# Softmax's division moved into the attention loop, with its outputs kept in SBUF, in a transformer layer with routed experts

**Profiler page.** One profiled execution on the slowest core, in us unless ns is written; L12 is line 12 of the kernel. 1 busy time (PEld: TensorE's weight loads), 2 busy tenths in 40 slices (PEclk: granted clock), 3 DMA queues, 4 the chain that ended last, 5 costly groups with the idle time before them and its releaser, 6 DMA issues. The chain is left out here.

```text
span 1310.3 us, 19843 instructions
## 1 busy us (share of the span) xinstructions
PE 1037.5 (79%) x5066; PEld 751.5 (57%) x5067; DVE 652.7 (50%) x1262; ACT 523.4 (40%) x971; POOL 459.1 (35%) x387
## 2 busy tenths in 40 slices
PE   6999699999999997267705987999999999997000
PEld 5777455555555553155503865878778778885000
DVE  3333365565656660265694433444344444444677
ACT  2121014545555454133421423565555565553111
POOL 4000101121111212000044776376764676422774
PEclk9999859999999999587956998999999999999555
DMA  8333562665646543634064978577765676532886
GB/s 308 123 115 119 152 139 84 183 157 165 180 144 183 158 134 100 203 101 118 25 264 176 344 274 321 183 248 251 276 218 202 247 269 243 193 112 94 242 293 220
DMA packets 97603, 247.65 MB, mean 189 GB/s; under 512 B 13264, under 2 KB 13776, under 8 KB 93328
## 3 DMA queue, kind: packets, MB, share of 16 engines
q1 hardware_dynamic: 81696, 161.60, 38.8%
q0 software_dynamic: 15856, 85.47, 18.5%
HBM read 144.92 MB, written 101.97 MB: 188 GB/s over the span
## 5 line engine op out<-in xcount | busy, mean ns | idle before, releaser
L1111 POOL TENSOR_TENSOR expert_w_lo<-w_raw,expert_w_hi 128x3072 fp32r<-128x3072 f32 x31 | 211.2, 6814 | 158.5 <-ACT expert_w_hi L1187 158.4
L443 DVE TENSOR_REDUCE mx<-ps_s 128x1 f32<-128x512 f32 (+3 forms) x384 | 196.6, 553 | 123.5 <-PE ps_s L462 94.7
L402 ACT ACTIVATE probs<-ps_st 128x512 f32<-128x512 f32 (+1 forms) x320 | 156.4, 551 | 163.6 <-PE ps_st L482 163.5
L105 PE MATMUL ps_gu<-expert_w_hi,xT_hi 128*128 (+1 forms) x384 | 153.0, 399 | 5.7 <-POOL expert_w_lo L1111 2.2
L375 POOL TENSOR_SCALAR_AFFINE_SELECT probs<-probs 128x256 f32<-128x256 f32 x128 | 51.2, 406 | 299.5 <-ACT probs L402 297.7
L1264 DVE TENSOR_SCALAR gu<-ps_gu 128x512 f32<-128x512 f32 x96 | 66.3, 691 | 176.1 <-PE ps_gu L105 176.1
L462 PE MATMUL ps_s<-ks,qs 96*128 96x512 f32 (+3 forms) x384 | 142.6, 396 | 14.1 <-DVE mx L435 12.9
L105 PE MATMUL ps_gu<-expert_w_hi,xT_lo 128*128 (+1 forms) x384 | 151.7, 395 | 0.0
L105 PE MATMUL ps_gu<-expert_w_lo,xT_hi 128*128 (+1 forms) x384 | 150.8, 393 | 0.0
L503 PE MATMUL ps_o<-probs,vs 128*64 128x512 f32 (+3 forms) x768 | 146.6, 503 | 0.0
L482 PE MATMUL ps_st<-qs,ks 97*128 97x512 f32 (+3 forms) x384 | 137.1, 395 | 1.3 <-ACT probs L402 1.3
(11 more groups left out here) (190 smaller groups left out, 1809.7 us busy)
## 6 DMA issues: line engine op xcount, KB each, us to landing
w_raw<-in_weights_dram POOLq DMA_DIRECT2D x30, 1536.0 KB, 7.0
xs<-zeros SPq DMA_DIRECT2D x32, 784.0 KB
xt<-xs SPq DMA_DIRECT2D x98, 256.0 KB, 2.8
ys<-y SPq DMA_DIRECT2D x96, 256.0 KB, 2.2
qs<-q_hi SPq DMA_DIRECT2D x64, 128.0 KB, 3.2
ks<-k_hi SPq DMA_DIRECT2D x64, 128.0 KB, 3.4
w_raw<-in_weights_dram SPq DMA_DIRECT2D x3, 1536.0 KB, 16.7
ys<-zeros_e POOLq DMA_DIRECT2D x9, 512.0 KB, 7.4
```

The costliest lines, as they stand in the source:

```text
L105: mm = pe.matmul(out, l, r, start=(first and n == 0), stop=(last and n == len(pairs) - 1))
L402: act.activation(probs[x][k % 3][:, lo:lo + n], ps_st[u % 3][:, 0:n], ACT.Exp).then_inc(exp_done, 1)
L443: dve.tensor_reduce(out, ps_s[n % 3][:, 0:w], AX.X, ALU.max).then_inc(s_taken, 1)
L1111: pool.tensor_tensor(w_lo[:, slot[q]], w_raw[q % RAW][:], f32(w_hi[:, slot[q]]), ALU.subtract).then_inc(w_low, 1)
```

**Old kernel.**

| | before |
|---|---|
| time, median of three runs | 1311.18 us (1309.2 to 1312.98) |
| time of the profiled execution | 1311.88 us |
| its span | 1310.3 us |
| TensorE busy | 1037.5 us (79%) |
| VectorE busy | 652.7 us (50%) |
| ScalarE busy | 523.4 us (40%) |
| GpSimd busy | 459.1 us (35%) |
| mean granted TensorE clock | 0.895 of full |

**Task.**

```python
def attn(x, w_qkv, w_out):                       # x: (2, 1024, 512), 16 heads of 32
    qkv = (x @ w_qkv).reshape(b, s, 3, HEADS, HEAD_DIM)
    q, k, v = qkv[:, :, 0], qkv[:, :, 1], qkv[:, :, 2]
    scores = einsum('bqhd,bkhd->bhqk', q / sqrt(HEAD_DIM), k)
    p = softmax(where(causal, scores, -1e10), axis=-1)
    return einsum('bhqk,bkhd->bqhd', p, v).reshape(b, s, 512) @ w_out
x = layernorm(x + attn(x, w_qkv, w_out))
logits = x @ router_w.T                          # 32 experts, the top 4 of each token
out = layernorm(x + routed_experts(x, logits) + shared_expert(x))
```

**Change tried.**

- In `attend`, two DMAs per output tile (`shift`) bring the denominators, which stand on the 32 rows beside each head's outputs, onto the rows of the outputs. VectorE takes the reciprocal of the 96x512 tile (`invert`), inside the stream of the row maxima after the ninth piece of a head, and GpSimd multiplies (`scale`). The quotient goes by DMA to a tile in SBUF: for the first batch a staging tile, for the second the place of the first batch's V.
- GpSimd splits the first batch's outputs and the output and router weights into high and low parts during `attend`; it splits the second batch's in `mix`. The last pair is inverted and scaled in `mix`.
- `mix` has no trip through DRAM. It is written out over the 16 token tiles in place of a loop over two batches, and works on the layer-norm tile in place, without ScalarE's copy of it.
- The identity matrix of `attend` is kept, and the block that made a second one is gone. `Kept` and V are allocated on the other side of SBUF.

```diff
+class Kept:
...
+        self.stage = m.sb("a_stage", [P, 2, S])
+        self.second = v_all[:, 0].rearrange("p k h d -> p (k h d)").rearrange("p (c t) -> p c t", t=S)
+        self.a_hi = m.sb("a_hi", [P, DC, S], F32R)
+        self.a_lo = m.sb("a_lo", [P, DC, S], F32R)
+        self.w_hi = m.sb("wo_hi", [P, DC, D], F32R)
+        self.w_lo = m.sb("wo_lo", [P, DC, D], F32R)
+        self.r_raw = m.sb("rw_raw", [P, DC, E])
+        self.r_hi = m.sb("rw_hi", [P, DC, P], F32R)
+        self.r_lo = m.sb("rw_lo", [P, DC, P], F32R)
...
+        self.o = [[m.sb(f"o{p}{g}", [P, 512]) for g in range(2)] for p in range(2)]
+        self.rd = [m.sb(f"rd{g}", [96, 512]) for g in range(2)]
...
+    def place(self, m, g):
+        return 2 * m + (1 if g == 1 else 2)
+    def rows_of(self, m, x, g):
+        at, cols = ((2 * m + x) % (P // HD)) * HD, slice(g * 512, (g + 1) * 512)
+        c = 2 * m // (P // HD)
+        return (self.stage[at:at + HD, c % 2, cols] if c < DC else self.second[at:at + HD, c - DC, cols])
+    def store(self, sp, m, g):
+        sp.wait_ge(self.scaled, self.place(m, g))
+        for x in range(2):
+            sp.dma_start(self.rows_of(m, x, g), self.o[m % 2][g][2 * x * HD:(2 * x + 1) * HD, :]).then_inc(self.o_out[m % 2][g], 16)
+    def invert(self, dve, m, g):
+        dve.wait_ge(self.den_in[g], 32 * (m + 1))
+        dve.reciprocal(self.rd[g][:], self.rd[g][:]).then_inc(self.inverted, 1)
+    def scale(self, pool, m, g):
+        o = self.o[m % 2][g][0:3 * HD, :]
+        pool.wait_ge(self.inverted, self.place(m, g))
+        pool.tensor_tensor(o, o, self.rd[g][:], ALU.mult).then_inc(self.scaled, 1)
...
+            def shift(m, g):
+                sp.wait_ge(o_done, kept.place(m, g))
+                if m > 0:
+                    sp.wait_ge(kept.scaled, kept.place(m - 1, g))
+                for x in range(2):
+                    sp.dma_start(kept.rd[g][2 * x * HD:(2 * x + 1) * HD, :],
+                                 o_sb[m % 2][g][(2 * x + 1) * HD:(2 * x + 2) * HD, :]).then_inc(kept.den_in[g], 16)
             def store(m, g):
-                p, cols = m % 2, slice(g * 512, (g + 1) * 512)
-                sp.wait_ge(o_done, 2 * m + (1 if g == 1 else 2))
-                for x in range(2):
-                    i = 2 * m + x
-                    sp.dma_start(attn_T[i * HD:(i + 1) * HD, cols], o_sb[p][g][x * W:x * W + HD, :]).then_inc(o_out[p][g], 16)
-                    sp.dma_start(den[i:i + 1, cols], o_sb[p][g][x * W + HD:x * W + HD + 1, :]).then_inc(o_out[p][g], 16)
+                if m == 0:
+                    sp.wait_ge(w_low, 1)
+                if 4 <= m < 8:
+                    sp.wait_ge(a_split, 2 * kept.place(m // 2 - 2, g))
+                if m == 8:
+                    sp.wait_ge(v_done, 16)
+                kept.store(sp, m, g)
...
                 if m + 1 < NP2:
                     send_row(2 * m + 2)
                 if m > 0:
-                    store(m - 1, 1)
+                    shift(m - 1, 1)
                 zero(2 * m, 0)
                 if m > 0:
-                    store(m - 1, 0)
+                    shift(m - 1, 0)
                 if m + 1 < NP2:
                     send_row(2 * m + 3)
+                if m > 0:
+                    store(m - 1, 1)
                 if 0 < m and 2 * m + RING - 2 < NH:
                     for x in range(2):
                         load(2 * m + RING - 2 + x)
+                if m > 0:
+                    store(m - 1, 0)
                 zero(2 * m + 1, 1)
...
+            def weights():
+                pool.wait_ge(w_in, 32)
+                pool.tensor_copy(kept.w_hi[:], w_raw).then_inc(w_high, 1)
+                pool.tensor_copy(kept.r_hi[:, :, 0:E], kept.r_raw[:]).then_inc(w_high, 1)
+                pool.wait_ge(w_high, 2)
+                pool.tensor_tensor(kept.w_lo[:], w_raw, f32(kept.w_hi[:]), ALU.subtract).then_inc(w_low, 1)
+                pool.tensor_tensor(kept.r_lo[:, :, 0:E], kept.r_raw[:], f32(kept.r_hi[:, :, 0:E]), ALU.subtract).then_inc(w_low, 1)
+            def split(c, g):
+                cols, n = slice(g * 512, (g + 1) * 512), 2 * kept.place(c, g)
+                for p in range(2):
+                    pool.wait_ge(o_out[p][g], 32 * (c + 1))
+                pool.tensor_copy(kept.a_hi[:, c, cols], kept.stage[:, c % 2, cols]).then_inc(a_split, 1)
+                pool.wait_ge(a_split, n - 1)
+                pool.tensor_tensor(kept.a_lo[:, c, cols], kept.stage[:, c % 2, cols], f32(kept.a_hi[:, c, cols]),
+                                   ALU.subtract).then_inc(a_split, 1)
             values(0)
             values(1)
             for m in range(NP2):
-                for k in range(2, NC_):
-                    masks(m, k)
-                    if k == 2 and 1 <= m and m + 1 < NP2:
-                        values(m + 1)
+                masks(m, 2)
+                if 1 <= m and m + 1 < NP2:
+                    values(m + 1)
+                if m in (3, 5, 7, 9):
+                    split((m - 3) // 2, 1)
+                masks(m, 3)
+                if m > 0:
+                    kept.scale(pool, m - 1, 1)
+                masks(m, 4)
+                if m in (3, 5, 7, 9):
+                    split((m - 3) // 2, 0)
+                masks(m, 5)
+                if m > 0:
+                    kept.scale(pool, m - 1, 0)
+                if m == 0:
+                    weights()
...
                     dve.tensor_reduce(out, ps_s[n % 3][:, 0:w], AX.X, ALU.max).then_inc(s_taken, 1)
+                    if n == 8 and i >= 5:
+                        kept.invert(dve, (i - 5) // 2, i % 2)
                 dve.wait_ge(s_taken, NP_ * (i + 1))
                 if i >= 2:
                     dve.wait_ge(row_done, i - 1)
                 dve.tensor_tensor(mx[p][:, 4:8], mx[p][:, 4:8], mx2[p][:, 4:8], ALU.max).then_inc(max_done, 1)
+            for m, g in ((NP2 - 3, 0), (NP2 - 2, 1), (NP2 - 2, 0)):
+                kept.invert(dve, m, g)
...
 def mix(...)
-            sp.dma_start(den_sb[:], compact(den)).then_inc(den_in, 16)
...
-                    sp.dma_start(compact(rden), den_sb[:]).then_inc(den_out, 16)
-                    sp.dma_start(w_raw[:], w_out.rearrange("(c p) n -> p c n", p=P)).then_inc(w_in, 16)
...
-                    sp.dma_start(a_rd[s][:, c, :], heads.rearrange("h (o t) -> h o t", o=1).to_broadcast([H // DC, HD, G])).then_inc(a_in[s], 16)
...
+                sp.dma_start(x1_all[:, g * TG:(g + 1) * TG, :],
+                             x[g * G:(g + 1) * G, :].rearrange("(t p) d -> p t d", p=P)).then_inc(x_in[g], 16)
+            for g in (1, 0):
+                kept.store(sp, LAST, g)
...
+            for g in (1, 0):
+                kept.scale(pool, LAST, g)
+            for s in range(2):
...
+                for c in range(DC):
+                    pool.tensor_copy(a_hi[1][:, c, cols], kept.second[:, c, cols]).then_inc(a_high, 1)
+                    pool.wait_ge(a_high, DC * s + c + 1)
+                    pool.tensor_tensor(a_lo[1][:, c, cols], kept.second[:, c, cols], f32(a_hi[1][:, c, cols]),
+                                       ALU.subtract).then_inc(a_low, 1)
...
-                act.activation(x1_all[:, bass.ds(n, 1), :], x1[:, t % 4:t % 4 + 1], ACT.Copy).then_inc(kept, 1)
...
-            with dve.Fori(0, B) as b:
-                divide(b, SUB * b, 0)
-                low(SUB * b, 0)
...
+            for g in (1, 0):
+                kept.invert(dve, LAST, g)
+            for n in range(NT):
+                norm(n)
...
-            pe.wait_ge(w_low, 2)
...
-            with pe.Fori(0, B) as b:
...
+            for n in range(NT + LAG):
+                if n < NT:
+                    out_project(n)
+                if n >= LAG + TG and (n - LAG) % TG == 0:
+                    route((n - LAG) // TG - 1)
+                if n >= LAG:
+                    turn(n - LAG)
+                if n >= LAG + TG and (n - LAG) % TG == 1:
+                    back((n - LAG) // TG - 1)
+            route(NG - 1)
+            back(NG - 1)
```

More of the change, by code:

```diff
@@ L76, with __init__ @@
 class Mem:
-    def __init__(self, nc, ctx):
-        self.nc, self.ctx = nc, ctx
+    def __init__(self, nc, ctx, side=None):
+        self.nc, self.ctx, self.side = nc, ctx, side
     def sb(self, name, shape, dt=F32):
-        return self.ctx.enter_context(self.nc.sbuf_tensor(name, shape, dt))
+        return self.ctx.enter_context(self.nc.sbuf_tensor(name, shape, dt, side=self.side))
     def ps(self, name, shape, dt=F32):
@@ L238, in _, with __init__, attend @@
                         mm.then_inc(made, 1)
-def attend(nc, q_hi, q_lo, k_hi, k_lo, v_all, attn_T, den, xs_zero):
+class Kept:
+    def __init__(self, m, v_all):
+        self.stage = m.sb("a_stage", [P, 2, S])
[9 more added lines that the diff above has]
+        self.rd = [m.sb(f"rd{g}", [96, 512]) for g in range(2)]
+        self.o_done = m.sem("o_done")
+        self.den_in = [m.sem(f"den_in{g}") for g in range(2)]
```

(225 more changed lines are left out.)

105 lines of the change are left out of this document (25 added, 80 removed).

**Forecast.** TensorE was taken to set the attention loop's pace. From 1311 us, pauses add 78, setup adds 2 and the projection saves 56, giving 1335 us; the stated prediction was 1336 us, range 1290 to 1380.

**Outcome.** New time over old: 1.0484, so slower.

The changed kernel takes 1374.39 us (median of four runs, 1368.68 to 1376.53; a fifth on record took 1378.47) against 1310.88 us before: a ratio of 1.0484, with a 95% interval of 1.0449 to 1.052. The profiled execution, the fastest of them, took 1368.68 us; its span is 1367.0 us, 56.7 us more than the profiled one before.

A forecast was written before the change was run, and what follows sets the result against it.

The forecast's parts named there:

- Direction and place: Attention loop: reciprocals delay the last three reductions, so in-order TensorE waits at the transpose; slower, chance 0.81.
- The slack: Attention loop: transpose of a head's maxima starts 0.5 us after VectorE's last maximum, leaving about 0.4 us.
- The price of one pause: Attention loop: each of 27 reciprocals loses TensorE about 2.9 us at the transpose, 78 us in all.
- the delay of the maximum: Attention loop: a 3.35 us reciprocal, with 0.19 us free on VectorE, makes the maximum some 3.2 us later.
- the granted clock: Attention loop: pauses might lower TensorE's clock and cost more; no size given, only a further upper bound.
- The gain: Projection stage: starts at about 522 us instead of 549.29, ends near 595 instead of 651, 56 us earlier.
- The stated setup of 2 us: Setup of the kernel: becomes longer and adds about 2 us.
- The sum: Whole kernel: 1311 + 78 + 2 - 56 = 1335 us.
- The strongest way to the other side: Attention loop: PSUM banks and V products mostly cover pauses, 1 us per reciprocal, 1284 us; chance of faster 0.15.

**Why the direction was right and the size wrong.**

The main cause of the slowdown: in the attention loop the change puts 27 VectorE reciprocals of 3.34 us ahead of the last three row-maximum reductions of a head, and TensorE, which executes in order, must wait for that maximum. The loop grew from 322.1 to 430.6 us. With the same reciprocals alone put into the old kernel, on a tile that nobody reads, the loop took 430.2 us and the kernel 1421.6 us; with the reciprocals of the changed kernel cut to 8 columns, and all its other new work left in, the loop took 325.2 us and the kernel 1267.3 us.

**Direction and place: right.** The prediction held that VectorE's pause ends at the transpose of the maxima and that only some 0.4 us of it is covered there. TensorE's waits at the transposes rose from 2.9 to 69.9 us. The slack was read well, too: with few exceptions at the start, the transposes began 0.40 and 0.52 us after the maximum in turn, and 0.06 us after it with the change.

**The price of one pause: a little too high.** It was put at 2.9 us, 78 us in all. The waits added are 67.0 us, so 2.5 us for each of the 27. The term that was too large is the delay of the maximum: it was put at 3.2 us and was 2.9 us. Counted from the end of the ninth piece on TensorE (a piece is a block of scores that VectorE reduces at once), the maximum was there after 5.12 us instead of 2.20 at one head, and after 5.78 instead of 2.83 at the next.

**The step that failed: the granted clock was left out of the sum.** The prediction let it widen the range ("it is more, which is why the upper bound lies further off") and priced it at nothing. It cost 41.5 us: the loop grew by 108.5 us, of which 67.0 us are added waits, and the same 1687 matmuls were busy 42.0 us longer. TensorE's clock has two levels here, 1.2 and 2.4 GHz. After one pause of 2.39 us the trace shows the granted clock at half, and matmuls of 512 columns going from 0.39 to 0.63 us; it fell so for 19 of the 27 pauses, and the mean clock of the loop went from 0.96 to 0.86 of full. Beyond the loop's first 27 us, which run at the lower level in both kernels, the changed one spent 95.6 us there and the old one none. Half of that, 48 us, is what the lower level can cost at most; part of that time was waiting anyway. With ten filler matmuls ahead of each such transpose, whose results nobody reads, the clock was 0.97, the loop took 391.9 us, 38.7 us less, and the kernel 1329.6 us; the waits for VectorE were filled there and not shortened. Why 8 of the pauses lowered nothing stays open. The Trainium skill, "TensorE: Matmul & The Clock Gate" (section "What's actually happening"), says that the clock gate is set by how busy the engine has lately been; these runs agree, at 0.86 with the pauses and 0.97 with them filled.

**The gain: about right.** The projection stage was to end 56 us earlier relative to the rest. From the last transpose to the last logits the kernel needs 104.6 us in place of 157.5, so 52.9 us less, and TensorE's idle time ahead of the first projection fell from 31.85 to 6.61 us. The stated setup of 2 us measured 1.2 us.

**The sum.** Forecast: 78 + 2 - 56 = +24 us. By the two profiled executions: 67.0 + 41.5 + 1.2 - 52.9 - 0.1 = +56.7 us. Had the clock's 41.5 us been in the sum, it would have come to 1377 us; 1374.4 was measured. That they meet so closely is partly luck: the pauses were put 11 us too high and the gain 3 us too high, and the medians of the two kernels lie 63.5 us apart, 6.8 us more than the two profiles.

**The strongest way to the other side**, a pause mostly covered by the PSUM banks and the products with V, did not come about. It can be had by another place and a cut in two: with reciprocals of the same columns in the old kernel, as halves of 1.74 us, one after a head's last maximum and one after the fourth piece of the next, TensorE waited 5.2 us for VectorE and the kernel took 1317.8 us, against 1421.6 us with them whole at the old place. In the changed kernel that order gave 1318.2 us: VectorE stood still for 24.5 us there until the denominators' DMAs had landed, and TensorE behind it. A kernel with these transfers earlier as well was not tried.

**What to carry to other kernels.**

Before the change VectorE was busy for 62% of the loop (198.8 of 322.1 us), and it could still not take 3.34 us more at the place chosen. Look for the consumer that waits for the engine's next result, and put new work behind that result and not ahead of it, in short parts; here the two were tried only together. Price new pauses of TensorE twice, as the wait and as matmuls at the lower clock after it; here the second came to 62% of the first (41.5 to 67.0 us). An engine that waits in order for a DMA in the middle of a tight stream passes that wait on, so the transfer has to be long done where its result is used.

**What the runs showed of the hardware.**

With a pause of about 2.5 us once in 14.4 us on average, in otherwise dense matmuls, the mean granted clock of the loop was 0.86; without the pauses it was 0.96, and with the pauses filled 0.97. The clock fell for 19 of the 27 pauses. VectorE's reciprocal took 3.34 us for 96x512 and 1.74 us for 96x256, which is 6.25 ns a column ((3339 - 1739) / 256), against 0.55 us for the subtraction and multiplication of a layer-norm tile of 512 columns. With the reciprocals cut to 8 columns, GpSimd's busy time in the loop doubled, from 55 to 108 us, and the loop was at most 3.1 us longer for it (325.2 us, 322.1 before).
